# Class rows of the routing stage moved amid the first images, and a new order of the matrices in each step

**Profiler page.** One profiled execution on the slowest core, in us unless ns is written; L12 is line 12 of the kernel. 1 busy time (PEld: TensorE's weight loads), 2 busy tenths in 40 slices (PEclk: granted clock), 3 DMA queues, 4 the chain that ended last, 5 costly groups with the idle time before them and its releaser, 6 DMA issues.

```text
span 785.1 us, 15021 instructions
## 1 busy us (share of the span) xinstructions
PE 710.4 (90%) x4633; PEld 624.2 (80%) x4634; DVE 330.0 (42%) x1003; ACT 296.2 (38%) x761; POOL 289.0 (37%) x324
## 2 busy tenths in 40 slices
PE   0887999999999999999999829999999999999994
PEld 0766889988887878778876728988999899999893
DVE  5576757654424234443443461323233232333320
ACT  0433655665433335444451303333233332333321
POOL 6022866676652243445432220222232232222222
PEclk9968989999689999999998859999999999999997
DMA  9515999400000990110011324121121122112210
GB/s 222 181 23 113 287 285 288 112 0 1 1 1 1 365 333 15 41 42 28 20 35 42 136 83 143 35 34 32 34 34 34 30 34 39 24 33 34 41 20 1
DMA packets 53219, 63.92 MB, mean 81 GB/s; under 512 B 6348, under 2 KB 48768, under 8 KB 53008
## 3 DMA queue, kind: packets, MB, share of 16 engines
q1 hardware_dynamic: 43616, 53.76, 23.7%
q0 software_dynamic: 8112, 9.04, 6.8%
q10 hardware_dynamic: 1456, 0.68, 0.4%
HBM read 31.01 MB, written 31.38 MB: 79 GB/s over the span
## 4 chain that ended last, share of the span: by engine, by line
PE 72%; DVE 10%; issue 6%; DMA 3%; ACT 3%; POOL 2%; SPq 1%; POOLq 0%; DVEq 0%; ACTq 0%
PE bank L1538 68%; DMA arena<-in_L_tok_Wa 2%; POOL small L502 1%; DVE small L481 1%; ACT dense L1514 1%; DVE arena L941 1%; DMA h<-arena 1%; PE bank L1991 1%; PE bank L1855 1%; PE bank L1716 1%; POOL arena L679 1%; DVE arena L494 1%; PE bank L1570 1%; ACT arena L1436 1%; DVE dense L1173 1%
## 5 line engine op out<-in xcount | busy, mean ns | idle before, releaser
L1538 PE MATMUL bank<-arena,dense 128*128 128x256 f32 (+3 forms) x1472 | 317.6, 386 | 14.7 <-ACT dense L1514 6.0
L1538 PEld LDWEIGHTS bank<-arena,dense 128*128 128x128 f32 (+1 forms) x1472 | 256.1, 194 | 58.1 <-issue 20.5
L1514 ACT ACTIVATE dense<-bank,small 128x128 f32<-128x128 f32 x320 | 91.3, 369 | 196.8 <-PE bank L1538 196.8
L766 POOL DMA_INDIRECT out_tokens<-dense,slot_ids x40 | 77.6, 1940 | 237.7 <-DVE dense L1291 206.2
L1538 PEld LDWEIGHTS bank<-dense 128*128 128x128 f32 x1280 | 150.4, 193 | 2.0
L1538 PE MATMUL bank<-dense 128*128 128x128 f32 x1280 | 150.5, 276 | 0.0
L1538 PE MATMUL bank<-dense,arena 128*128 128x256 f32 (+2 forms) x656 | 107.7, 358 | 1.2 <-ACT arena L1378 0.7
L1538 PEld LDWEIGHTS bank<-dense,arena 128*128 128x128 f32 (+2 forms) x656 | 85.4, 193 | 19.2 <-issue 6.8
L679 POOL TENSOR_TENSOR arena<-arena 128x512 f32<-128x512 f32 x64 | 80.3, 1278 | 40.3 <-ACT arena L1398 40.3
L1538 PE MATMUL bank<-arena 128*128 128x34 f32 (+7 forms) x756 | 82.7, 304 | 1.3 <-issue 0.5
L1538 PEld LDWEIGHTS bank<-arena 128*128 128x128 f32 (+4 forms) x756 | 75.4, 179 | 9.5 <-issue 5.4
(11 more groups left out here) (213 smaller groups left out, 545.1 us busy)
## 6 DMA issues: line engine op xcount, KB each, us to landing
routed_rows<-x SPq DMA_DIRECT2D x8, 2385.0 KB, 26.1
arena<-in_L_ffn_w SPq DMA_DIRECT2D x16, 1024.0 KB
dense<-routed_rows SPq DMA_DIRECT2D x40, 132.5 KB
arena<-in_x SPq DMA_DIRECT2D x4, 512.0 KB, 7.0
arena<-in_L_attn_w SPq DMA_DIRECT2D x2, 1024.0 KB
out_tokens<-h SPq DMA_DIRECT2D x8, 256.0 KB
h<-arena SPq DMA_DIRECT2D x13, 128.0 KB
dense<-in_L_ffn_rw SPq DMA_DIRECT2D x1, 1024.0 KB, 9.5
```

The lines of the kernel that those rows point to most:

```text
L766: pool.indirect_dma_start(out=sums[:, :], out_offset=bass.IndirectOffsetOnAxis(ap=slot_ids[par][:, 0:1], axis=0), in_=y[par], in_offset=No ...
L1514: act.activation(hT[par][:, k, :], psUP[par][c][:, P * m:P * m + P], ACT.Silu, bias=b1now[par][:, k:k + 1]).then_inc(hT_sb, 1)
L1538: return pe.matmul(out, lhsT, rhs, start=start, stop=stop, **kw)
```

**Old kernel.**

| | us |
|---|---|
| three runs | 788.77, 864.84, 785.71 (median 788.77) |
| the profiled execution | 786.85 |
| its span, first to last instruction | 785.1 |
| busy: PE / DVE / ACT / POOL | 710.4 / 330.0 / 296.2 / 289.0 |
| mean granted clock of PE | 0.94 |

**Computes.**

```python
x = residual + attn @ w_out.T + b_out
x = _layernorm(x, gamma, beta)
h = jax.nn.gelu(x @ w1.T + b1, approximate=False)
x = x + h @ w2.T + b2
x = _layernorm(x, gamma, beta)
...
logits = jax.nn.silu(jnp.einsum('bsd,dh->bsh', x, rw1) + rb1)
logits = jnp.einsum('bsh,he->bse', logits, rw2) + rb2
k_logits, k_index = jax.lax.top_k(logits, TOPK)
k_prob = jax.nn.softmax(k_logits, axis=-1)
...
    h = jax.nn.silu(xf @ w1[e] + b1[e]) @ w2[e] + b2[e]
    out = out + we[:, None] * h
```

**Patch.** The ninth group is gone from the end. The class rows' work is cut into pieces that stand inside steps 1, 2 and 3 on every engine, with semaphores of their own (`c_...`) and buffers of their own, which DVE zeroes in the attention stage. On PE the class rows (padded from 8 to 32 columns) are now the stationaries of both first matrices and of the second MLP matrix, on four column groups, and the weights stream past them; the result is copied out by ACT (`class_part`), turned back by `class_unturn`, and goes through eight small activations (`class_hidden`).

In each step PE does `mlp_out(g)` right behind `hidden(g)`, with `xm_T(g-1)` between them; `x1_T(g+1)`, `ranks(g-2)` and pieces of the class rows stand inside `mlp_out`; `router_out(g-2)` stands inside `hidden(g)`; and the first router matrix of the image before is the last thing in the step. DVE does `norm_x1` ahead of `choose`, ACT does the copies and the Tanh ahead of the router's Silu. The loops are written out. On POOL `scatter(5)` moves behind the last square roots. SP's waits count the class rows by the new semaphores.

POOL:

```diff
+                if g >= 1:
+                    root(pool, link, P, T, m_var, m_root, 2 * g - 1)
+                    root(pool, link, P, T, m_var, m_root, 2 * g)
+                if g + 1 < B:
+                    root(pool, link, P, T, x_var, x_root, g + 2)
+                if g == 1:
+                    root(pool, link, B, 1, c_xvar, c_xroot, 1, c_mv, c_rstd)
+                if g + 1 < B:
                     affine(g + 1, 1 - par)
-                if not peeled or g >= 2:
+                if g == 1:
+                    affine(B, 0)
+                if g == 2:
+                    root(pool, link, B, 1, c_mvar, c_mroot, 1, c_mv, c_rstd)
+                    root(pool, link, B, 1, c_mvar, c_mroot, 2, c_mv, c_rstd)
+                if g == 3:
+                    scatter(B, 0)
+                if 2 <= g < B - 1:
                     scatter(g - 2, par)
...
-            for g in (B - 2, B - 1, B):
+            root(pool, link, P, T, m_var, m_root, 2 * B - 1)
+            root(pool, link, P, T, m_var, m_root, 2 * B)
+            for g in (B - 3, B - 2, B - 1):
                 scatter(g, g % 2)
```

VectorE: the class rows' zeros, written in the attention stage:

```diff
                     dve.wait_ge(relaid[4], 16 * T * (B - 4))
+                    dve.memset(c_x1T[:, :, :], 0.0)
+                    dve.memset(c_xmT[:, :, :], 0.0)
+                    dve.memset(c_gT[:, :, :], 0.0)
                     link(dve.memset(c_qw[:, :, :], 0.0))
                     dve.tensor_copy(c_qw[:, :, 0], c_qf).then_inc(c_done, 1)
```

VectorE:

```diff
+                if g == B - 1:
+                    dve.wait_ge(scat1, 32 * T * (g // 2))
+                dve.tensor_copy(dst, placef[0:n, :, 0:tiles, 0]).then_inc(c_placed if tail else place_ready, 1)
...
+                finish_rows(g - 1, 1 - par)
+                if g + 1 < B:
                     norm_x1(g + 1, 1 - par)
-                if peeled and g == 1:
+                if g == 1:
                     dve.wait_ge(c_out_ps, 1)
                     dve.tensor_tensor(cx[0:B, 1, :], psL[1][0:B, 0:D], cx[0:B, 1, :], ALU.add).then_inc(c_x1, 1)
-                    dve.wait_ge(c_x1, 1)
-                if not peeled or g >= 2:
+                    norm_class()
+                if g == 3:
+                    choose(B, 0)
+                    settle(B, 0)
+                if g >= 2:
+                    choose(g - 2, par)
+                if g == 2:
+                    finish_class()
+                if g >= 2:
                     settle(g - 2, par)
-            for g in range(1, 3):
+            for g in range(1, B):
                 routing_step(g, g % 2)
...
             finish_rows(B - 1, 1)
-            finish_rows(B, 0)
             for g in (B - 2, B - 1):
                 choose(g, g % 2)
                 settle(g, g % 2)
-            choose(B, 0)
-            settle(B, 0)
```

ScalarE:

```diff
+            def class_hidden(nth, func, bias, dst, read):
+                act.wait_ge(c_unturned, nth)
+                for m in range(KH):
+                    c0 = P * (m % 2) + GROUP * (m // 2)
+                    ins = act.activation(dst[:, m, 0:B], psCT[:, c0:c0 + B], func, bias=bias[:, m:m + 1])
+                ins.then_inc(read, 1)
...
+                hidden(g, 8 * g - 4, ACT.Gelu, b1T, gT, IMG, range(0, 1))
+                if g == 3:
+                    class_logits()
+                if g == 2:
+                    logits_T(g - 2)
+                hidden(g, 8 * g - 4, ACT.Gelu, b1T, gT, IMG, range(1, 2))
+                if g > 2:
+                    logits_T(g - 2)
+                hidden(g, 8 * g - 4, ACT.Gelu, b1T, gT, IMG, range(2, 4))
+                if g == 2:
+                    class_part(c_mlp_ps, 1, psCT)
+                xm_T(g - 1, 1 - par)
+                if g + 1 < B:
                     x1_T(g + 1, 1 - par)
-                if not peeled or g >= 2:
-                    gate_halves(g - 2, T, P)
-            for g in range(1, 3):
+                if g == 3:
+                    gate_halves(B)
+                if g >= 2:
+                    gate_halves(g - 2)
+                hidden(g - 1, 8 * g, ACT.Silu, rb1T, rT, IMG, range(0, 2))
+                if g == 1:
+                    class_x1T()
+                if g == 2:
+                    class_xmT()
+                hidden(g - 1, 8 * g, ACT.Silu, rb1T, rT, IMG, range(2, 3))
+                if g <= 2:
+                    class_part(c_up_ps, g, psCU)
+                hidden(g - 1, 8 * g, ACT.Silu, rb1T, rT, IMG, range(3, 4))
+                if g == 1:
+                    class_hidden(1, ACT.Gelu, b1T, c_gT, c_gelu_sb)
+                if g == 2:
+                    class_hidden(2, ACT.Silu, rb1T, c_rT, c_silu_sb)
+            for g in range(1, B):
...
+            hidden(B - 1, 8 * B - 4, ACT.Silu, rb1T, rT, IMG, range(0, 2))
+            gate_halves(B - 2)
+            hidden(B - 1, 8 * B - 4, ACT.Silu, rb1T, rT, IMG, range(2, 4))
+            logits_T(B - 1)
+            gate_halves(B - 1)
```

TensorE: the class rows' pieces:

```diff
+            def class_up(w, src, turned_):
+                pe.wait_ge(turned_, 1)
+                for k in range(KD):
+                    for i in range(4):
+                        ins = mm(psCU[GROUP * i:GROUP * (i + 1), 0:D], src[:, k, :], w[:, k, D * i:D * (i + 1)],
+                                 k == 0, k == KD - 1)
+                ins.then_inc(c_up_ps, 1)
+            def class_unturn(nth):
+                pe.wait_ge(c_part, nth)
+                for i in range(2):
+                    ins = pe.transpose(psCT[:, P * i:P * (i + 1)], lgT[:, P * i:P * (i + 1)], ident)
+                ins.then_inc(c_unturned, 1)
+            def class_mlp_out():
+                pe.wait_ge(c_gelu_sb, 1)
+                for k in range(KH):
+                    p0 = GROUP * (k % 4)
+                    ins = mm(psCT[p0:p0 + GROUP, 0:D], c_gT[:, k, :], w2T[:, k, :], k < 4, k >= 4)
+                ins.then_inc(c_mlp_ps, 1)
+            def class_sum():
+                pe.wait_ge(c_part, 2)
+                mm(psCS, sel, lgT[:, :]).then_inc(c_sum_ps, 1)
```

TensorE: the order of a step and of the tail:

```diff
             pe.wait_ge(router_loaded, 16 * 2)
             def routing_step(g, par):
-                peeled = isinstance(g, int)
-                mlp_use = 8 * g - 4 if not peeled or g else 0
-                def router_use(g):
-                    return 8 * g if not isinstance(g, int) or g <= B else 8 * g - 4
-                if not peeled or g >= 2:
-                    router_out(g - 2, par, router_use(g - 1))
-                if not peeled or g <= B:
-                    pe.wait_ge(x1T_sb, g + 1)
-                    hidden(mlp_use, w1T, x1T[par], B if peeled and g == B else IMG)
-                if peeled and g == 1:
+                mlp_use, router_use = 8 * g - 4, 8 * g
+                pe.wait_ge(x1T_sb, g + 1)
+                hidden(mlp_use, w1T, x1T[par], IMG, range(0, 1))
+                if g == 3:
+                    class_router_out()
+                if g == 2:
+                    router_out(g - 2, par, router_use - 8)
+                hidden(mlp_use, w1T, x1T[par], IMG, range(1, 2))
+                if g > 2:
+                    if g == 3:
+                        pe.wait_ge(c_lgT_sb, 1)
+                    router_out(g - 2, par, router_use - 8)
+                hidden(mlp_use, w1T, x1T[par], IMG, range(2, 3))
+                if g == 3:
+                    class_router_sum()
+                hidden(mlp_use, w1T, x1T[par], IMG, range(3, 4))
+                if g == 1:
                     class_out()
-                if not peeled or g >= 2:
+                if g == 3:
+                    pe.wait_ge(c_gap, 1)
+                if g >= 2:
                     router_sum(g - 2, par)
-                if not peeled or 1 <= g <= B + 1:
-                    xm_T(g - 1, 1 - par)
-                if not peeled or 1 <= g <= B + 1:
-                    pe.wait_ge(xmT_sb, g)
-                    hidden(router_use(g), rw1, xmT[1 - par], B if peeled and g - 1 == B else IMG)
-                if not peeled or g + 1 <= B:
+                if g == 2:
+                    class_mlp_out()
+                xm_T(g - 1, 1 - par)
+                if g == 3:
+                    ranks(B)
+                mlp_out(g, par, 0, mlp_use, range(0, 4))
+                if g == 2:
+                    class_sum()
+                mlp_out(g, par, 0, mlp_use, range(4, KH))
+                if g + 1 < B:
                     x1_T(g + 1, 1 - par)
-                if not peeled or g >= 2:
+                mlp_out(g, par, 1, mlp_use, range(0, 4))
+                if g >= 2:
                     ranks(g - 2)
-                if not peeled or g <= B:
-                    for j in range(1 if peeled and g == B else T):
-                        mlp_out(g, par, j, mlp_use)
-            for g in range(1, 3):
+                mlp_out(g, par, 1, mlp_use, range(4, KH))
+                pe.wait_ge(xmT_sb, g)
+                hidden(router_use, rw1, xmT[1 - par], IMG, range(0, 2))
+                if g == 1:
+                    class_turn(c_xh, cx[0:B, 2, :], c_x1T_ps)
+                if g == 2:
```

(33 more changed lines are left out.)

316 lines of the change are left out of this document (173 added, 143 removed).

**Outcome.** Change in run time: -1.6%.

The changed kernel takes 775.12 us (median, 774.72 to 775.21), against 788.38 us for the kernel before: a ratio of 0.984, with a 95% interval of 0.982 to 0.987. One execution of the kernel before took 864.84 us; it stands among the four behind that median but not in the ratio, which is taken over fast executions alone. The change is 1.6% less, inside the 2% that count as no change. The forecast was 770 us; the range, 765 to 781, holds the result. The profiled execution took 775.04 us, its span is 773.3 us, and the span of before was 785.1 us: 11.8 us less, where 16.6 were forecast.

What follows compares the result with a forecast made beforehand. TensorE work was taken to bound the kernel (72% of the span). Steps 5.7, tail 8.9 and hand-over 3.3 make 17.9 us, less 1.3 for hand-overs: 16.6 off 786.85, 770 us; own range 766 to 774, stated 765 to 781.

Steps and rivals of the forecast that it cites:

- The two waits of a step: PE's waits for VectorE's last normalisation and ScalarE's copy, 5.0 + 2.6 us in all, lose their cause: 7.2 us less.
- PE doesn't take the waits back: Rival: six new cuts per step between small and full matmuls cost what the waits gave, 777 us; chance 0.12.
- The class pieces and the early steps: Class rows' matrices, transposes, sum, router pieces and ranks inside steps 1 to 3 add 5.7 us of PE work.
- its large wait: PE stands about 2.7 us before ranks(1) in step 3, the Tanh being behind the copy of x1_T(4).
- the sum of the new waits: New PE waits in step 3, for Silus, a copy and ranks(1): 3.3 us, bounds 0.6 and 6.
- the first rival: Early steps stall longer and the clock falls twice, in step 3 and image 7's router: 6.6 us, 777 us; chance 0.25.
- ScalarE's table loads: In step 2, Gelu's table load lasts 1.28 us, next activation 0.02 us later, without the skill page's drain of 1.38 us.
- The tail: From image 7's MLP end to its places: 26.2 us instead of 35.1, 8.9 us saved.
- The hand-over: From image 7's places to the experts' first transpose: 10.2 us instead of 13.5, 3.3 saved, scatter ending last.
- The allowance: Some twenty-five new hand-overs between engines at 0.05 us each: 1.3 us taken off the gain.
- the rivals at 777 us: Clock falling in step 3 and image 7's router, chance 0.25; new cuts costing PE what the waits gave, 0.12.
- POOL as the bound: Rival: image g - 2's scatters delay POOL's square root, chain about 13 us against PE's 15.7; 802 us at 14 us; chance 0.05.

Runs made afterwards that it cites:

- best version: Changed kernel with choose(B) and the class Tanh earlier, ranks(1) behind mlp_out(3), image 7's gates before its ranks wait, third tile's rows before the weights: 764.35 us, ratio 0.972.
- the Tanh first: Changed kernel with ScalarE's Tanh of the class rows moved ahead of the copy of x1_T(4) in step 3: 771.51 us, ratio 0.982.
- sixteen additions in step 5: Kernel of 764.35 us with sixteen idle VectorE additions ahead of choose(3) in step 5, where there is no class work: 772.19 us, run once.
- the one with the old order: Changed kernel with the router's first matrix ahead of mlp_out(g) again in steps 4 to 6, ranks(g - 2) left inside mlp_out: 799.40 us, ratio 1.017.

**Why the prediction was right or wrong, point by point.**

*The two waits of a step* went as the forecast said: steps 4 to 6 at 24.25 us (24.3 to 24.6 were forecast), with PE's work of 24.16 us in them. "PE doesn't take the waits back" didn't happen, and the experiments put the order's worth at 1.0 us a step.

*The class pieces and the early steps.* Steps 1 to 7 take 176.0 us, where 171.2 were forecast. In the best version, which has no wait at the two ranks, they take 168.1 us (242.12 to 410.24), and the forecast without its large wait comes to 171.2 - 2.7 = 168.5: the pieces were priced rightly. The step that failed is the sum of the new waits. It had 3.3 us (0.6 to 6). The traces have 3.9 us of waits, and 4.0 us of slow clock behind them, 4.6 us more: step 3 takes 7.6 us more than in the best version, of which 1.15 and 2.48 are the waits. The large one, `ranks(1)`, was right in place, cause and size (2.48 us; 2.7 forecast): the Tanh behind the copy of `x1_T(4)`. Two things were mis-sized. `choose(B)` was not walked with POOL beside it, and took 3.14 us, so that `ranks(B)` waited too. And the clock was left to a rival, where the wait should have carried it: the first rival (two falls, 777 us, 0.25) named the mechanism and its place. Two falls came, both in step 3 and neither at image 7's router, and they cost 4.0 us, not 6.6.

What the forecast set against that rival, PE standing 1.3 us of two at full clock, was true and weighed too much. Here the clock stayed up after a wait of 0.97 us and fell after 1.15, 2.48, 3.21, 4.31 and 5.67 us. Why it fell after 1.15 is open: 8-column matmuls and transposes stand ahead of that wait, full matmuls ahead of the one of 0.97. Nor does the length settle when it falls. Ahead of `ranks(7)` in the tail PE stands for 2.2 us in all these kernels; the three matmuls behind take 1.45 us in the changed kernel (clock 0.50) and 1.02 us with the Tanh first, while with sixteen additions in step 5 they run at 1.00 to their end, and the clock falls to 0.50 only behind them, at about 443.7 us:

```profile
442.88 0.83 PE L1645 MATMUL bank<-small 128*128 128x24 f32 x6 [2.21 <-DVE small L1176]
```

The Trainium skill, page "TensorE: Matmul & The Clock Gate", Part 1, has the low clock as the state that activity lifts; the two levels seen here, 1.0 and 0.5, and the falls after the waits agree with it.

*ScalarE's table loads* wait for nothing, as the earlier trace rows had it: in step 3 eight small Silus end at 295.97, the load starts at 295.99, and the Gelu follows at 297.28, 1.28 + 0.01 us later.

*The tail* was right: 26.9 us for 26.2, the largest difference being the ranks at the low clock, 1.45 us, where 1.1 was taken between two rows. *The hand-over* too: the scatter ends last, and SyncE's load comes 8.6 us after the places (8 forecast); the landing took 2.6 us in place of 2.0, inside its bounds. *The allowance* of 1.3 us for hand-overs was not needed. The missing 4.8 us are thus 4.8 in the steps, 0.7 in the tail and 0.6 in the hand-over, less the allowance, with the parts that are hardly touched evening out. The forecast's own range was 766 to 774 us; that the stated range, 765 to 781, holds 775 is owed to the rivals at 777 us that widened it.

*POOL as the bound* did not happen, but its walk was exact: the chain behind four scatters, forecast at about 13 us, is 12.8 us, in step 5 of the changed kernel (344.8 to 357.6) as in the one with the old order; it was hidden as long as `mlp_out` stood where the change put it, and showed at once, 4.2 us a step and the clock on top, when that cover was taken away.

**What to carry to other kernels.**

A wait of the engine that bounds the kernel is not priced by its length: where TensorE stands for one to three microseconds, the same again may be lost behind it, and the cheap cure is a move of one small instruction (a Tanh, a choice, a rank) by a few places on the engine that is late. When small VectorE instructions sit on the path, look at what GpSimd does in the same microsecond, and price them from rows with that neighbour. And a reordering that gives two things at once (an earlier hand-over, a later request) holds together only as a whole: undoing half of it was worse than undoing all.

**What the runs showed of the hardware that was not expected.**

VectorE and GpSimd slow each other. Beside POOL's 128x256 additions, four `TENSOR_SCALAR` of 128x8 in the best version's step 5 took 2.13 us, against 0.63 without them, and the whole `choose(3)` 4.5 us against 2.1 when the idle additions pushed it behind; POOL's own instructions, 1.40 us for two, took 1.71 and 1.77 beside VectorE's 128x256 additions, and the longest of these 0.84 us, where the shortest took 0.42. Instructions that search or sort (an index search 0.15 to 0.16 us, two MAX8 0.24, in both cases) were not touched. The Trainium skill, page "SBUF — State Buffer", section "Who interferes with whom", has a pair of ports that the two engines share under an exclusive lock, held for the whole instruction, taken by VectorE's instructions with two SBUF inputs or in a 2-port mode. The trace agrees so far: the time added to three instructions of `choose(B)`, 0.26 to 0.43 us, is less than one POOL instruction (0.70 us), and the index search is free of it.

A small load behind large ones on one queue: the third tile's rows, 132.5 KB, landed 9.8 us after their issue behind 3 MB of weights, where the median of the forty such loads is 2.1 us. Issued ahead of the weights, they no longer kept PE waiting.
